# A selective scan: ScalarE makes the clip of one block of channels, and the wait for the end's loads moves to the first skip term

## The diff under test

ScalarE makes the decays of the first channel block (16 of 64 streams) in two passes: `relu(10 - a * delta)` into the ring, stream by stream, in place of the exponential, and later, step by step, `exp(v - 10)` in place over the 256 elements of a step (`floors`). This is the exponential and the clip of that block. VectorE clips the other three blocks, 768 elements. Each clip now stands in its own step, where it stood one step ahead; the wait counts of GpSimd follow that. The list of decays by step is spread from 12 steps to 13, and the floors fill the others. At the start VectorE no longer waits for the end's loads before it clears the ring; it waits for them before the first skip term (the outputs of block 0).

```diff
--- before.py
+++ after.py
@@ -506,7 +506,9 @@
 NBK = L // TB
 NH2 = 2 * NC_
 NSTR = MI * NS
-EXPS_AT = [0, 0, 6, 5, 5, 6, 5, 5, 6, 5, 5, 6, 5, 5, 0, 0]
+DECAYS_AT = [0, 0, 5, 5, 5, 5, 5, 5, 5, 4, 5, 5, 5, 5, 5, 0]
+FLOOR_AT = {9: (16,), 15: (17, 18, 19, 20, 21), 0: (6, 7, 8, 9, 10), 1: (11, 12, 13, 14, 15)}
+NFL = NS
 DA_MIN = float(np.exp(np.float32(-10.0)))
 SUMS_AT = [0, 9, 9, 9, 9, 9, 9, 10, 0, 9, 9, 9, 9, 9, 9, 10]
 EVICT_AT = {0: (1, 0, 1), 5: (1, 1, 0), 8: (1, 1, 1), 13: (0, 0, 0)}
@@ -521,7 +523,7 @@
     ring_v = ring[:].rearrange("p c b (s w) -> p c b s w", w=W1)
     ring_m = ring[:].rearrange("p c b (m n w) -> p c b m n w", n=NS, w=W1)
     decay = sb("sc_decay", [P, NSTR])
-    tiny = sb("sc_tiny", [P, 1])
+    ten, minus_ten, tiny = sb("sc_ten", [P, 1]), sb("sc_minus_ten", [P, 1]), sb("sc_tiny", [P, 1])
     ident = sb("sc_ident", [P, P])
     dl = [sb(f"sc_dl{q}", [P, MI, B, TB]) for q in range(2)]
     ut = [sb(f"sc_ut{v}", [6 * CH, NC_ // 2, B, DI], BF16) for v in range(2)]
@@ -546,7 +548,8 @@
     in_u, in_c = ([sem(f"sc_in_{n}{q}") for q in range(2)] for n in "uc")
     fed, scan_done, head_done = (sem(f"sc_{n}") for n in "fed scan head".split())
     sq_done, ss_done, lg_done, scl_done = (sem(f"sc_{n}") for n in "sq ss lg scl".split())
-    exp_done, clip_done, c_done, y_mm, y_out = (sem(f"sc_{n}") for n in "exp clip cmul y_mm y_out".split())
+    exp_done, floor_done, clip_done, c_done, y_mm, y_out = (
+        sem(f"sc_{n}") for n in "exp floor clip cmul y_mm y_out".split())
     in_x, in_z, gated = (sem(f"sc_{n}") for n in "in_x in_z gated".split())
     stored = [sem(f"sc_stored{q}") for q in range(2)]
     end_in, end_head, end_mul, end_mm, end_out = (sem(f"sc_end_{n}") for n in "in head mul mm out".split())
@@ -721,9 +724,18 @@
                             if x == 0:
                                 act.wait_ge(head_done, (k - 1) * NH2 + 2)
                             act.wait_ge(y_mm, (k - 2) * 8 + 4 + d + 1)
-                    act.activation(ring_v[:, u * NC_:(u + 1) * NC_, :, x, 1:],
-                                   dl[u][:, d].rearrange("p b (c t) -> p c b t", t=CH), ACT.Exp,
-                                   scale=decay[:, x:x + 1]).then_inc(exp_done, 1)
+                    out = ring_v[:, u * NC_:(u + 1) * NC_, :, x, 1:]
+                    step = dl[u][:, d].rearrange("p b (c t) -> p c b t", t=CH)
+                    if x < NFL:
+                        act.activation(out, step, ACT.Relu, scale=decay[:, x:x + 1], bias=ten[:]).then_inc(exp_done, 1)
+                    else:
+                        act.activation(out, step, ACT.Exp, scale=decay[:, x:x + 1]).then_inc(exp_done, 1)
+
+            def floors(k, u, h):
+                if h == 0:
+                    act.wait_ge(exp_done, k * NSTR + NFL)
+                own = ring_v[:, u * NC_ + h // 2, h % 2, 0:NFL, 1:]
+                act.activation(own, own, ACT.Exp, bias=minus_ten[:]).then_inc(floor_done, 1)
 
             def turn(k, u, m, first, last):
                 for h in range(NH2):
@@ -733,9 +745,9 @@
                     if not (first and h < 2):
                         act.wait_ge(ss_done, s - 1)
                     act.activation(sq[b][:], ring_v[:, u * NC_ + h // 2, b, :, CH], ACT.Square).then_inc(sq_done, 1)
-                    done = sum(EXPS_AT[:h])
+                    done = sum(DECAYS_AT[:h])
                     if not last:
-                        decays(k + 1, 1 - u, m + u, done, done + min(1, EXPS_AT[h]), first)
+                        decays(k + 1, 1 - u, m + u, done, done + min(1, DECAYS_AT[h]), first)
                     act.wait_ge(ss_done, s + 1)
                     act.activation(lg[b][:], ss[b][:], ACT.Ln, scale=1.0 / (H_MAX * H_MAX), bias=tiny[:])\
                        .then_inc(lg_done, 1)
@@ -744,14 +756,21 @@
                         act.wait_ge(fed, s + 3)
                     act.activation(scl[b], lg[b][:], ACT.Exp, scale=-0.5).then_inc(scl_done, 1)
                     if not last:
-                        decays(k + 1, 1 - u, m + u, done + min(1, EXPS_AT[h]), done + EXPS_AT[h], first)
+                        decays(k + 1, 1 - u, m + u, done + min(1, DECAYS_AT[h]), done + DECAYS_AT[h], first)
+                    for x in FLOOR_AT.get(h, ()):
+                        if x < NH2:
+                            floors(k, u, x)
+                        elif not last:
+                            floors(k + 1, 1 - u, x - NH2)
 
             act.preload_act_table_set(LN_EXP)
             act.wait_ge(consts, 32)
             act.activation(decay[:], decay[:], ACT.Exp).then_inc(a_done, 1)
             act.wait_ge(a_done, 2)
-            act.wait_ge(cleared, 1)
+            act.wait_ge(cleared, 3)
             decays(0, 0, 0, 0, NSTR, True)
+            for h in range(6):
+                floors(0, 0, h)
             turns(act, turn)
 
         @block.vector
@@ -761,6 +780,8 @@
                 dve.wait_ge(y_mm, k * 8 + half * 4 + 2 * q + 2)
                 if half == 0 and q == 0 and not (isinstance(k, int) and k < 2):
                     dve.wait_ge(stored[u], 16 * m)
+                if isinstance(k, int) and k == 0:
+                    dve.wait_ge(end_in, 16 * (B + 3))
                 dve.wait_ge(in_x, 16 * (k + 1))
                 src = py[q][:].rearrange("p (m b t) -> p m b t", m=2, b=B)
                 now = slice(half * 64, half * 64 + 64)
@@ -776,7 +797,7 @@
             def clip(k, u, h):
                 if h == 0:
                     dve.wait_ge(exp_done, (k + 1) * NSTR)
-                own = ring_v[:, u * NC_ + h // 2, h % 2, :, 1:]
+                own = ring_v[:, u * NC_ + h // 2, h % 2, NFL:, 1:]
                 dve.tensor_scalar(own, own, DA_MIN, None, ALU.max).then_inc(clip_done, 1)
 
             def norm(s, b):
@@ -795,27 +816,25 @@
                         back, half, q = EVICT_AT[h]
                         if not (first and back):
                             outputs(k - back, (u - back) % 2, m, half, q)
-                    if h < NH2 - 1:
-                        clip(k, u, h + 1)
-                    elif not last:
-                        clip(k + 1, 1 - u, 0)
+                    clip(k, u, h)
                     if not (first and h == 0):
                         norm(s - 1, 1 - b)
                     if h == 0:
                         dve.wait_ge(zero_done, 2 if isinstance(k, int) and k < 2 else 2 * k)
                     dve.wait_ge(clip_done, s + 1)
+                    dve.wait_ge(floor_done, s + 1)
                     dve.wait_ge(head_done, s + 1)
                     flat = ring[:, slot, b, :]
                     dve.tensor_tensor_scan(flat, flat, inp[b][:, 0:WS], 0.0, ALU.mult, ALU.add).then_inc(scan_done, 1)
 
+            dve.memset(ten[:], 10.0).then_inc(cleared, 1)
+            dve.memset(minus_ten[:], -10.0).then_inc(cleared, 1)
             dve.memset(tiny[:], 1e-30).then_inc(cleared, 1)
             dve.sem_inc(head_done, 2)
-            dve.wait_ge(end_in, 16 * (B + 3))
             for q in range(2):
                 dve.memset(ring_v[:, q * NC_:(q + 1) * NC_, :, :, 0], 0.0).then_inc(zero_done, 1)
             dve.wait_ge(a_done, 1)
             dve.tensor_scalar(decay[:], decay[:], -1.0, None, ALU.mult).then_inc(a_done, 1)
-            clip(0, 0, 0)
             turns(dve, turn)
             norm(NBK * NH2 - 1, 1)
             for b in range(B):
@@ -851,8 +870,8 @@
                         pool.wait_ge(in_c[h // NC_], 16 * (2 * m + u + 1))
                     g = ring_m[:, u * NC_ + c, b, :, :, 0:CH]
                     own = ct[h // NC_][:, b, :, c % 4 * CH:(c % 4 + 1) * CH].unsqueeze(1).broadcast_to([P, MI, NS, CH])
-                    if not (last and h >= NH2 - 2):
-                        pool.wait_ge(clip_done, s + 3)
+                    if not (last and h == NH2 - 1):
+                        pool.wait_ge(clip_done, s + 2)
                     pool.tensor_tensor(g, g, own, ALU.mult).then_inc(c_done, 1)
                     if h >= NH2 - MI and not first:
                         gate(k - 1, 1 - u, h - (NH2 - MI))
```

## The computation

```python
delta = jnp.clip(jax.nn.softplus(xc @ dt_proj_w.T + dt_proj_b), 0.0001, 10.0)
A = -jnp.exp(A_log)
flags = jnp.arange(L) % 16 == 15
def step(h, inp):
    d_t, B_t, C_t, x_t, flag = inp
    dA = jnp.exp(jnp.clip(d_t[..., None] * A, -10.0, 0.0))
    dBx = d_t[..., None] * B_t[:, None, :] * x_t[..., None]
    h = dA * h + dBx
    hn = jnp.maximum(jnp.linalg.norm(h, axis=-1, keepdims=True), 1e-06)
    scale = jnp.where(hn > 10.0, 10.0 / hn, 1.0)
    h = jnp.where(flag, h * scale, h)
    y_t = jnp.sum(C_t[:, None, :] * h, axis=-1) + D * x_t
    return (h, y_t)
y = y * jax.nn.silu(z)
```

## The kernel as it stood

| what | value |
|---|---|
| time, median of 3 runs | 3432.93 us (3431.56 to 3438.51) |
| the profiled execution | 3431.84 us, span 3430.1 us |
| VectorE scan (L809), busy, mean of one | 615.7 us, 2405 ns, x256 |
| VectorE clip (L780), busy, mean of one | 200.4 us, 783 ns, x256; idle before 25.7 us, for ScalarE |
| VectorE norm (L784), 545 to 1345 us | idle before 5.3 us, 5.2 of it for ScalarE's square |
| ScalarE decays (L724), busy, mean of one | 446.2 us, 500 ns, x1024; idle before 33.1 us, for `sc_decay` |
| ScalarE, 545 to 1345 us, waits for VectorE | 105.3 us for the scan (square), 102.8 us for the norm (log) |
| GpSimd multiply by C (L856), mean of one | 2187 ns; idle before 332.8 us, for the clip |
| first load of `sc_dl`, issue to landing | 5.4 us |
| ScalarE's activation table load before the stage | 1.28 us |

### One profiled run, no edit

One profiled execution on the slowest core, in us unless ns is written; L12 is line 12 of the kernel. 1 busy time (PEld: TensorE's weight loads), 2 busy tenths in 40 slices (PEclk: granted clock), 3 DMA queues, 4 the chain that ended last, 5 costly groups with the idle time before them and its releaser, 6 DMA issues. The chain is left out here.

```text
span 3430.1 us, 50391 instructions
## 1 busy us (share of the span) xinstructions
PE 2551.4 (74%) x14867; PEld 1518.8 (44%) x14955; DVE 2218.2 (65%) x3718; ACT 1619.7 (47%) x3287; POOL 1218.7 (36%) x864
## 2 busy tenths in 40 slices
PE   5778517777777777736735998998999996529994
PEld 2333207777777777633311333333333332426672
DVE  6666439999999999164445776776777771432222
ACT  3333346667676764132210666666666666301220
POOL 0101116777777777333550222222221322250003
PEclk9999758989999999768865999999999998759997
DMA  3333345565656553412232010110110100431113
GB/s 126 113 123 113 125 90 103 120 124 115 130 112 127 110 116 78 132 45 99 92 114 78 4 54 11 50 52 9 53 50 9 54 6 5 144 136 35 34 32 109
DMA packets 233420, 277.18 MB, mean 81 GB/s; under 512 B 26176, under 2 KB 180416, under 8 KB 228256
## 3 DMA queue, kind: packets, MB, share of 16 engines
q1 hardware_dynamic: 224400, 257.87, 28.7%
q0 software_dynamic: 8848, 17.18, 1.6%
HBM read 179.03 MB, written 95.95 MB: 80 GB/s over the span
## 5 line engine op out<-in xcount | busy, mean ns | idle before, releaser
L1471 DVE TENSOR_REDUCE at_pmx<-at_p 128x1 f32<-128x512 f32 (+3 forms) x1280 | 724.9, 607 | 297.9 <-PE at_p L1327 149.8
L856 POOL TENSOR_TENSOR sc_ring<-sc_ring,sc_ct 128x1024 f32<-128x1024 f32 x256 | 559.8, 2187 | 332.8 <-DVE sc_ring L780 332.8
L1450 ACT ACTIVATE at_p<-at_p 128x1024 f32<-128x1024 f32 (+3 forms) x640 | 543.7, 893 | 271.0 <-PE at_p L1393 147.4
L809 DVE TENSOR_TENSOR_SCAN sc_ring<-sc_ring,sc_inp 128x1088 f32<-128x1088 f32 x256 | 615.7, 2405 | 0.0
L678 PE MATMUL sc_py<-sc_ring,sc_ident 128*128 128x128 f32 x4096 | 564.3, 296 | 4.1 <-POOL sc_ring L856 4.1
L1327 PE MATMUL at_p<-at_k,at_q 96*128 96x512 bf16 (+3 forms) x1280 | 431.9, 366 | 147.2 <-DMA at_v<-scr_v 72.8
L678 PEld LDWEIGHTS sc_py<-sc_ring,sc_ident 128*128 128x128 f32 x4096 | 526.9, 207 | 4.8 <-POOL sc_ring L856 4.3
L724 ACT ACTIVATE sc_ring<-sc_dl,sc_decay 128x256 f32<-128x256 f32 x1024 | 446.2, 500 | 36.6 <-DVE sc_decay L817 33.1
L662 PE MATMUL sc_inp<-sc_diag,sc_ut 96*128 96x272 bf16 (+4 forms) x1536 | 183.3, 257 | 277.5 <-DVE sc_ring L809 248.1
L1327 PEld LDWEIGHTS at_p<-at_k,at_q 96*128 96x128 bf16 x1280 | 115.5, 97 | 538.4 <-DVE at_pmx L1471 418.2
L1389 PE MATMUL at_p<-at_q,at_k 128*128 128x512 bf16 (+3 forms) x1193 | 337.2, 348 | 14.1 <-ACT at_p L1450 9.0
(11 more groups left out here) (231 smaller groups left out, 3500.8 us busy)
## 6 DMA issues: line engine op xcount, KB each, us to landing
sc_ct<-scr_ct SPq DMA_DIRECT2D x32, 1024.0 KB, 7.1
sc_ut<-scr_ut SPq DMA_DIRECT2D x192, 128.0 KB, 5.5
sc_diag<-scr_dg SPq DMA_DIRECT2D x192, 68.0 KB, 5.2
scr_ut<-pj_ut SPq DMA_DIRECT2D x24, 512.0 KB, 3.8
scr_zs<-pj_zs SPq DMA_DIRECT2D x8, 1024.0 KB, 4.5
scr_xc<-pj_xc SPq DMA_DIRECT2D x8, 1024.0 KB, 4.9
scr_dl<-pj_dl SPq DMA_DIRECT2D x8, 1024.0 KB, 4.6
sc_dl<-scr_dl SPq DMA_DIRECT2D x16, 512.0 KB, 8.7
```

The lines of the kernel that those rows point to most:

```text
L809: dve.tensor_tensor_scan(flat, flat, inp[b][:, 0:WS], 0.0, ALU.mult, ALU.add).then_inc(scan_done, 1)
L856: pool.tensor_tensor(g, g, own, ALU.mult).then_inc(c_done, 1)
L1450: act.activation(pt[n % 2][:, 2 * s:2 * s + 2, dk * P:], p2[s][:, :, dk * P:], ACT.Exp, scale=float(HD) ** -0.5).then_inc(e_done, 1)
L1471: dve.tensor_reduce(pmx[:, qb % 2, a, j, kc:kc + 1], p1[j % 2][:, 0:width], AX.X, ALU.max)\
```

## Measured

The kernel now needs 0.97% less time.

The changed kernel takes 3400.05 us, median of 4 runs (3395.22 to 3403.46), against 3432.24 us for the kernel before in the same runs: ratio 0.9903, 95% interval 0.9883 to 0.9923. It is 32 us faster, where 58 were forecast, and above the forecast range (3361 to 3391 us). The profiled execution has a span of 3395.8 us.

A forecast was written before the change was run, and what follows sets the result against it. VectorE was taken to set the pace in the scan stage, the other engines waiting for it. From 3432.9 us, 29 for the start and 34 for the clip came off and 5 for costs were added: 3375 us, range 3361 to 3391.

The forecast's parts named there:

- The start: Before the first scan: moving VectorE's wait for the end's loads starts the decays about 29 us earlier, all reaching that scan.
- The price of the clip: VectorE's clip in the scan stage: 768 instead of 1024 elements saves 0.13 to 0.15 us in each of 256 steps, 34 us.
- The costs: Scan stage: late squares from ScalarE's added work, and matmuls at a low clock, together allowed 5 us.
- ScalarE's slack: Scan steps: ScalarE gets about 3.0 us of work against 3.08; after five operations the square comes late and norm waits.
- the strongest way to a slower kernel: ScalarE, scan stage: Relu and Exp reload the activation table at every change, 270 us, about 3600 us in all; slower: chance 0.04.

## Review

### Why the direction was right and the size wrong

**The start: right.** It was said that the decays begin 29 us earlier once VectorE no longer waits for the end's loads, and that all of it reaches the first scan. The decays started 29.2 us earlier, the first scan 28.2. That part alone, in the kernel before, brought 28 us (3431.65 to 3403.85 us); the first scan moved from 490.0 to 461.5. It is nearly the whole measured gain of 32 us.

**The price of the clip: right.** 0.13 us a step was forecast from the distance between the clip's and the norm's start. An ordinary step fell from 3.21 to 3.08 us, and the clips' busy time from 200.4 to 165.2 us.

**The costs: mis-sized, and here the forecast failed.** 5 us were allowed for late squares (ScalarE's part of the norm) and for matmuls at a low clock together. VectorE's wait for ScalarE's square grew from 6.7 to 32.2 us, by 25.5 instead of 5, and from first to last scan the stage gained only 4.4 us of the 34. The main cause of the miss is that two interruptions reach VectorE through that square: a reload of ScalarE's instructions, which is new, and late feeds of TensorE, which are old and cost more now. Before its square ScalarE had waited 133 us for scans, and now it waits 25. With its added work left out it waits 87 there, and a late feed costs the norm 0.6 us at most instead of 1.4.

1. *The jump back of ScalarE's loop.* The floors made the loop's body longer; the changed kernel loads 5 packets of instructions (40 KB) in each pass, the kernel before none. At five jumps ScalarE stood 3.3 to 3.6 us each with work due, the norm waited 15.8 us for it in all, and those steps took 6.4 to 6.8 us instead of 3.3. With the loop written out and nothing else changed they take 3.32 us, the stand is gone, and the kernel takes 3391.4 us. The forecast counted ScalarE's work in operations and never as instructions in a loop.
2. *The late feed of TensorE.* After the one step in eight that has no sums, its clock falls to 1.2 GHz, the next sums take up to 4.19 us instead of 2.26, and the feed comes late. The forecast named this and put it, together with the late squares, at 5 us, about the 5.3 us of waits in the kernel before. Before, a late feed cost the norm 0.9 us at most; the step was 0.13 us longer and ScalarE could be late by some tenths (argued, not shown by a run of its own). Without floors and Relu late feeds still cost the norm 18 us, but 0.6 us each at most; with them a single one costs up to 1.4 us, since five long operations stand between scale and square. With 9 of 16 states summed, these waits are gone and the kernel takes 3388.4 us, some 5 us of it by the smaller sums behind the last scan. Also, the slow sums last longer or shorter from kernel to kernel: over 4.1 us in 10 of 30 cases before, in 13 of 30 in the changed kernel, in 17 of 27 with the loop written out, in 30 of 31 without floors. Why was not tried.

With both removed, and every floor still on ScalarE, the norm waits 0.4 us, the stage from first to last scan takes 851.0 us (31.7 less than before) and the kernel 3368.9 us; some 5.7 us of that are the smaller sums behind the last scan (26.5 us there instead of 32.2), which leaves 3374.5. That is near the 3375 us forecast, but the forecast held 5 us for the very costs that are removed here; without them it is 3370, and the kernel without floors and Relu and with 9 of 16 states comes to 3370.1 when the same 5.7 us are put back. The two losses are not additive: removed singly they give 9 and 12 us, together 31. In part this is because slow sums that run while VectorE stands at the jump cost nothing, as in blocks 6, 8 and 10 of the 16; in part the slow sums only fell otherwise from run to run.

**ScalarE's slack: seen, and too little made of it.** It was said that about 3.0 us of work against a step of 3.08 leaves hardly any slack, and that the square comes late where five operations follow the scale. By themselves these late squares cost next to nothing (0.4 us of waits with both interruptions removed); what counts is that little is left to absorb an interruption. Relu was taken to cost what the exponential costs, and it does not: 593 ns against 499. It stretches a step by 0.1 us at most (3.17 to 3.18 at step 4 of many blocks, 3.07 without Relu and floors and with 9 of 16 states summed). No reload of the activation table appeared in the scan stage, so the strongest way to a slower kernel did not come true.

Left open: the norm's wait grew by 25.5 us and between first and last scan the kernel missed its forecast gain by about 30; the other 4 us were not traced. Why the low clock comes in some blocks a few matmuls earlier than in others wasn't tried, nor was a run made that leaves all sums in and holds the clock up.

### What to carry to other kernels

When the pacing engine is shortened, list for each other engine not only its work per step but what interrupts it (a jump of its loop, a stretch at the lower clock) and whether the slack that hid this is still there; an idle time "that costs nothing" may have been what paid for it. Where an engine gets more instructions in a loop, look at the first operation of a pass and at the instruction queue: a wait called "issue" there, together with packets that the kernel before did not move, was a reload at the jump (3.3 to 3.6 us here). Packets alone do not show it: with the loop written out 3 of them moved between 790 and 900 us and ScalarE stood nowhere. A start-up wait for loads that only the end needs is cheap to move; here it was worth 28 us.

### What the runs showed of the hardware that was not expected

- A jump back costs ScalarE 3.3 to 3.6 us when the loop's body is reloaded (5 packets, 40 KB a pass; 256 activations in a body), and nothing shows when it is not (0 packets, 224 activations). The traces record 340 and 306 instructions of ScalarE in the two bodies.
- An activation of 256 elements with a bias tile beside a scale tile took 593 ns, one with the scale tile alone 499; the first is a Relu and the second an exponential, and no run separates the function from the tile. The floors, exponentials with a bias tile and no scale tile, take 493 ns. The Trainium skill, page "ScalarE: Activation LUTs", section "What ACT_TABLE_LOAD costs", puts about 93 ns on each operand of that kind; the 94 ns between the two agree with that, if the function costs nothing.
- 18 matmuls of sums (128x128, f32) take 4.19 us where the granted clock is 0.50 throughout, and 2.26 us at full clock.
